# A two-layer graph network on one core: the two blocks of its first layer joined into one tile loop

## The chip, the core and the metric

The kernel runs on one core of a Trainium2 chip. Its engines are TensorE (PE; its weight loads are PEld), VectorE (DVE), ScalarE (ACT), GpSimd (POOL) and SyncE (SP); 16 DMA engines move data. The metric is the time of one execution on the device in microseconds (us); the kernel before took 423.09 us, the median of three runs (422.86 to 423.53).

## What is computed

`x` has 1354 rows of 512 features, `adj` is a 0/1 matrix of 1354 x 1354 with a few entries in each row, and 10000 pairs of nodes carry scores. Two layers follow each other.

```python
def layer0(x, adj, pairs, Wq, bq, Wk, bk):
    q = (x[sub] @ Wq.T + bq).reshape(-1, 8, 64); k = (x[obj] @ Wk.T + bk).reshape(-1, 8, 64)
    scores = zeros(8, n, n); scores[:, sub, obj] = (q * k).sum(-1) / 8
    scores = where(adj == 0, -inf, scores); scores[:, i, i] = 1e-7
    return softmax(scores, axis=2).sum(axis=0) / 8 @ x
x = layernorm(x + layer0(x, ...))

def layer1(x, adj, W, a1, a2, W1..b4):
    Wh = x @ W                                  # 8 heads of 64
    e = leaky_relu(Wh @ a1 + (Wh @ a2).T, 0.2)  # where adj > 0
    h = elu(softmax(e) @ Wh)
    return relu(relu(relu(h @ W1.T + b1) @ W2.T + b2) @ W3.T + b3) @ W4.T + b4
x = layernorm(x + layer1(x, ...))
```

Since few of the 10000 pairs meet an entry of `adj`, nearly every row of layer 0 is a plain mean of its neighbours' rows and its own; the rows of the at most 128 pairs that do meet one (the "slots") are computed separately and written over them.

## The kernel before

The 1354 rows are 11 tiles (`NT`) of 128, the last of 74. The program is three blocks; between two blocks all engines meet, and a flag in memory decides with which code they go on. With the data at hand the flags choose the sparse code.

The first block (`prep`, line 153) turns each tile of `adj` to bf16 (`mask_code`, L376), transposes it in 11 pieces on PE (`flip`, L462), copies the result out on ACT (`near0`, L251), cuts its diagonal out (L405), counts neighbours (`DG`, L469) and multiplies by `x`, which was split into three bf16 parts (33 products of 128x512, `mix`, L474). ACT keeps the sum (`keep_y`, L270) and its queue stores it. VectorE lists each row's neighbours (`neighbours`, L382 to L399), ACT makes the slot masks of layer 1 (`slots_of`, L281 to L285, with `slot_mask`, L513 to L517). VectorE also multiplies the weights by `a1` and `a2` (L438, L442) after all tiles. GpSimd fetches `adj` at the 10000 pairs with 79 indirect DMAs (L322). All of the transposed matrix (`near0T`) is kept, and two PSUM banks alternate for the sum.

The second block (`records`, line 707) scales and adds the residual and normalises rows in groups of four tiles (`norm`, L1094 to L1101; the inverse root is a power on GpSimd, L835), transposes each tile (`flip`, L947), projects it to a record of 528 values (`wh`, L952) and stores both. Between the tiles stand the steps of the slots in an order written out by hand: one-hot rows of the pairs (L1129), indices (L1133), four gathers (L851, L855), queries and keys (L1023), attention (L1170 to L1198), their own rows (L1203 to L1207) and their records. It ends with the table of gathers for layer 1 (L1212 to L1220), a test of the scores' spread (L1235 to L1248) and two scatters of the slots' rows (L864, L869).

The third block (`layer1_sparse`, line 1485) is layer 1 from the records. In all blocks the order on each engine is that of the text; semaphores tie the engines together. Scratch buffers are cut out of a few big ones that the blocks share.

```python
            for t in range(NT):                       # first block, TensorE
                if t + 1 < NT:
                    flip(t + 1, (t + 1) % 2)
                if t >= 1:
                    first_slots(t - 1)
                mix(t, t % 2)
```

## Time and profile before

| what | value |
|---|---|
| median of 3 runs | 423.09 us (422.86 to 423.53) |
| the profiled execution | 421.94 us, its span 420.2 us |
| PE, PEld | 309.6 us (74%), 187.0 us (45%) |
| DVE | 273.3 us (65%) |
| ACT | 152.5 us (36%) |
| POOL | 202.4 us (48%) |

The busy shares and the granted TensorE clock over the span, in 40 slices of 10.5 us (a digit is tenths, 9 is 90% or more):

```profile
PE   0107999999983298779998144688899999898830
DVE  5488766655691899567566236557686987875560
ACT  2192466656760255321233022033244343433200
POOL 2677778788772200400001068878787787000100
PEclk9999999999988578989999655878899999999985
```

The first block fills slices 0 to 12, the second 13 to 22, the third the rest. A row of the trace in time order has the start in us, the duration, the engine and line, the operation, what it writes and reads, how many were merged, and in brackets how long the engine had been idle before and what ended that.

### The profile page before, as it was taken

To read this page: it belongs to the slowest core of one execution; us is meant where nothing else is said; L and a number is where in the kernel's file an instruction comes from. 1 tells how busy PE (TensorE), PEld (TensorE's weight loads), DVE (VectorE), ACT (ScalarE), POOL (GpSimd) and SP (SyncE) were. 2 spreads that over 40 slices of the span, in tenths; PEclk is the share of its full clock that TensorE was granted. 3 is DMA by queue.
4 is the path that set the end of the run, shared out by engine and by line. 5 is a ranking of instruction groups with operands and counts; after the bars stand their busy time and mean duration, and the time that the engine had idled before them with its cause. 6 is when DMAs were issued, how large, how long until landed. Compare 5 with 4: busy or idle time off the path is not lost. (4 is left out here: it accounts for less than half of the span.)

```text
span 420.2 us, 5453 instructions
## 1 busy us (share of the span) xinstructions
PE 309.6 (74%) x1907; PEld 187.0 (45%) x1907; DVE 273.3 (65%) x610; ACT 152.5 (36%) x299; POOL 202.4 (48%) x172
## 2 busy tenths in 40 slices
PE   0107999999983298779998144688899999898830
PEld 0103555555531277555786023333464556564310
DVE  5488766655691899567566236557686987875560
ACT  2192466656760255321233022033244343433200
POOL 2677778788772200400001068878787787000100
PEclk9999999999988578989999655878899999999985
DMA  8822343433100723441221155675656655100221
GB/s 284 213 60 66 102 169 98 128 123 97 43 27 15 250 82 122 159 133 50 101 101 40 35 120 155 200 202 156 186 168 174 172 158 171 30 25 17 102 111 55
DMA packets 28699, 49.37 MB, mean 118 GB/s; under 512 B 11779, under 2 KB 12816, under 8 KB 28662
## 3 DMA queue, kind: packets, MB, share of 16 engines
q1 hardware_dynamic: 18778, 27.11, 20.0%
q0 software_dynamic: 8192, 18.96, 16.8%
q10 hardware_dynamic: 1692, 2.85, 1.9%
q8 instruction: 18, 0.29, 0.3%
q14 instruction: 19, 0.16, 0.1%
HBM read 37.60 MB, written 11.71 MB: 117 GB/s over the span
## 5 line engine op out<-in xcount | busy, mean ns | idle before, releaser
L322 POOL DMA_INDIRECT wqk<-in_adj,eidx x79 | 93.5, 1184 | 31.7 <-issue 23.8
L1566 POOL DMA_INDIRECT qk<-node_records,nbr x46 | 67.8, 1473 | 14.8 <-issue 13.9
L474 PE MATMUL TP<-featT,qk 128*128 128x512 bf16 x242 | 57.2, 395 | 0.0
L1797 PE MATMUL Zg<-qk,nodes 128*128 128x512 f32 x92 | 47.0, 666 | 5.5 <-DVE qk L1685 5.5
L952 PE MATMUL s_WP<-wcat,featT 128*128 128x264 f32 x176 | 45.8, 408 | 0.7 <-ACT featT L881 0.7
L952 PEld LDWEIGHTS s_WP<-wcat,featT 128*128 128x128 f32 x176 | 34.0, 200 | 7.6 <-issue 1.4
L474 PEld LDWEIGHTS TP<-featT,qk 128*128 128x128 bf16 x242 | 23.6, 101 | 28.4 <-issue 4.4
L1797 PEld LDWEIGHTS Zg<-qk,nodes 128*128 128x128 f32 x92 | 19.4, 214 | 28.1 <-issue 21.9
L462 PE MATMUL MT<-identb,work 128*128 128x128 bf16 x121 | 9.7, 236 | 27.0 <-DVE work L376 17.7
L474 PE MATMUL TP<-qk 128*128 128x512 bf16 x121 | 27.9, 379 | 0.0
L376 DVE TENSOR_SCALAR work<-work 128x1354 bf16<-128x1354 f32 (+1 forms) x11 | 10.1, 917 | 26.3 <-DMA work<-in_adj 19.1
L1566 POOL DMA_INDIRECT work<-node_records,nbr x18 | 23.6, 1313 | 5.5 <-issue 5.5
L1685 DVE TENSOR_TENSOR qk<-qk,nodes 128x3072 f32<-128x3072 f32 (+1 forms) x8 | 25.7, 3217 | 0.0
L1574 POOL TENSOR_TENSOR stat<-stat,nodes 128x8 f32<-128x8 f32 (+1 forms) x2 | 2.5, 1264 | 48.2 <-DVE stat L1711 48.2
L1598 ACT ACTIVATE work<-MPg,bias 128x256 f32<-128x256 f32 (+1 forms) x25 | 12.2, 496 | 33.5 <-PE MPg L1764 33.4
L835 POOL TENSOR_TENSOR stat<-stat,work 128x4 f32<-128x4 f32 (+1 forms) x3 | 3.0, 984 | 42.1 <-DVE stat L1082 42.1
L462 PEld LDWEIGHTS MT<-identb,work 128*128 128x128 bf16 x121 | 8.5, 106 | 29.2 <-DVE work L376 17.7
L1832 PE MATMUL OPg<-w4T,work 128*128 128x512 f32 x44 | 19.9, 597 | 1.2 <-ACT work L1598 1.2
L1764 PE MATMUL MPg<-qk,w1T 128*128 128x256 f32 (+1 forms) x80 | 19.9, 402 | 0.7 <-ACT qk L1605 0.7
L390 DVE MAX8 cand<-wqk 128x8 f32<-128x339 f32 (+3 forms) x44 | 19.2, 500 | 0.4
L1797 PE MATMUL Zg<-work,nodes 128*128 128x512 f32 x36 | 17.7, 646 | 1.7 <-DVE work L1685 1.7
L270 ACT COPY x<-TP 128x512 f32<-128x512 f32 x11 | 6.5, 586 | 33.8 <-PE TP L474 33.8
(320 smaller groups left out, 583.0 us busy)
## 6 DMA issues: line engine op xcount, KB each, us to landing
work<-in_adj SPq DMA_DIRECT2D x10, 677.0 KB
adj_x_rows<-x ACTq DMA_DIRECT2D x10, 256.0 KB
x_rows<-x SPq DMA_DIRECT2D x10, 256.0 KB
node_records<-nodes SPq DMA_DIRECT2D x10, 256.0 KB
x<-x_rows SPq DMA_DIRECT2D x10, 256.0 KB, 3.9
nodes<-in_x SPq DMA_DIRECT2D x2, 1024.0 KB, 7.0
out<-x SPq DMA_DIRECT2D x1, 2048.0 KB
wqk<-in_adj,eidx POOLq DMA_INDIRECT x79
```

Source lines behind the costliest of these rows:

```text
L322: nc.gpsimd.indirect_dma_start(out=got[:, c:c + 1], out_offset=None, in_=adj.rearrange("a (b k) -> (a b) k", k=1), in_offset=bass.Indirect ...
L376: nc.vector.tensor_scalar(codet[t % 2][0:rows, 0:N], adjt[t % 2][0:rows, :], 1.0, None, ALU.is_equal).then_inc(code_ready, 1)
L390: top = nc.vector.max(cand[0:rows, 8 * k:8 * k + 8], keys[0:rows, c0:c1])
L462: last = nc.tensor.transpose(MT[k][:, j * P:(j + 1) * P], codet[k][:, j * P:(j + 1) * P], identb[:, :])
L474: last = nc.tensor.matmul(TP[:, k, :], near0T[:, j, t * P:(t + 1) * P], xpart[n][:, j, :], start=(j == 0 and n == 0), stop=(j == NT - 1 an ...
L952: last = nc.tensor.matmul(bank[:, 0:HR], rows[:, f, :], wcat[:, f, half * HR:(half + 1) * HR], start=(f == 0), stop=(f == FT - 1))
L1566: nc.gpsimd.indirect_dma_start(out=G[t % 3][:, c, :], out_offset=None, in_=v["rec_dram"], in_offset=bass.IndirectOffsetOnAxis(ap=nbr[:, t, ...
L1598: nc.scalar.activation(dst, MP[:, m[0] % 2, 0:w], ACT.Relu, bias=bias[:, b:b + 1]).then_inc(mm_used, 1)
L1685: TT(g[:, 0:n], g[:, 0:n], wgt[t % 2][:, 0:n].rearrange("p c (h d) -> p c h d", d=1) .to_broadcast([P, n, HEADS, DK]), ALU.mult).then_inc( ...
L1764: last = nc.tensor.matmul(MP[:, m[0] % 2, 0:w], l, r, start=(n == 0), stop=(n == len(terms) - 1))
L1797: last = nc.tensor.matmul(Z[:, t % 2, :], slots[t % 2][:, c, :], G[t % 3][:, c, 0:D], start=(c == 0), stop=(c == chunks(t) - 1))
L1832: last = nc.tensor.matmul(OP[:, t % 2, :], o3[:, f, j * P:(j + 1) * P], w4T[:, f, :], start=(f == 0), stop=(f == 1))
```

## The change

The first and the second block become one block, `front`, with one loop over the tiles. Step s of that loop multiplies tile s and, between its products, finishes tile s - 1: it adds the residual, normalises, transposes, projects and stores it. This is done before the first flag is known; that flag is gone, its test (the count of slots) is folded into the second one, and where the one flag that is left says no, the whole of both layers is computed anew by the dense code. The third block keeps its instructions but has buffers of its own, a memset of the last tile's pad rows, and SP waits for it.

In detail: `mix` writes one PSUM bank `Y` and not two, and `near0` is two buffers instead of the whole matrix. The scale by the degree goes into the normalisation (`degree`, `epsrow`), which is per tile: VectorE computes mean and variance, ACT a square root (`normalise`), VectorE the reciprocal with one Newton step (`finish_norm`), ACT the scaling (`apply`); the powers on GpSimd are gone. A record leaves in one DMA of 528 columns. The slots' steps stand at fixed places of the loop: Wq and Wk turned at s = 4, columns at 6, one-hots and indices at 7, gathered rows and queries at 8, scores at 9, shares at 10. The one-hots are made in ten pieces of 8 columns (`CC`), all operands bf16, in two buffers, where there were five of 16 in four buffers with one operand fp32. `a1` and `a2` are applied between the neighbours of tiles 0 and 1. The first load is the first tile of `adj`.

```diff
-        prep(nc, sem, v)
-        (flag,) = load_flag(nc, flags[0:1, 0:1])
-        with nc.If(flag == 1):
-            records(nc, sparse_sem, v, True)
-        with nc.Else():
-            ...
+        front(nc, sem, v)
         (flag,) = load_flag(nc, flags[0:1, 1:2])
```

TensorE's part:

```diff
+            def first_slots(t):
+                pe.wait_ge(count_ready, t + 1)
+                if t >= 1:
+                    pe.wait_ge(u_ready, t)
+                    pe.wait_ge(y_kept, t)
+            ...
+            for s in range(NT + 1):
+                if s + 1 < NT:
+                    flip(s + 1)
+                if s < NT:
+                    first_slots(s)
+                    degrees(s)
+                    mix(s, 0)
+                if s >= 1:
+                    turn_x(s - 1)
+                if s == 7:
+                    places()
+                if s == 8:
+                    turn_rows()
+                if s == 9:
+                    spread_scores()
+                if s < NT:
+                    mix(s, 1)
+                    mix(s, 2)
+                if s == 8:
+                    queries()
+                if s == 4:
+                    pe.wait_ge(wq_in, 32)
+                    flip_blocks(nc, pe, qk_jobs, (PA, PB), ident, wqk_full, wqk_used)
+                if s == 7:
+                    pick()
+                if s >= 1:
+                    wh(s - 1)
+                ...
+                if s == 7:
+                    spread_keys()
+                    spread_unique()
+                if s == 9:
+                    own_rows()
+            make_tables()
```

ScalarE's part:

```diff
+            for s in range(NT + 1):
+                if s + 1 < NT:
+                    turn(s + 1)
+                if s >= 1:
+                    normalise(s - 1)
+                    apply(s - 1)
+                    keep_flip(s - 1)
+                if s == 4:
+                    keep_blocks(nc, act, qk_jobs, (PA, PB), wqk_full, wqk_used)
+                ...
+                if s < NT:
+                    slots_of(s)
+                    degree(s)
+                    keep_y(s)
+                if s == 9:
+                    act.wait_ge(args_ready, 1)
+                    nc.scalar.activation(t8[:, :, :], t8[:, :, :], ACT.Exp)
+                    nc.scalar.activation(ex3, ex3, ACT.Exp).then_inc(exp_ready, 1)
+                if s >= 1:
+                    record(s - 1)
```

VectorE's part:

```diff
+            neighbours(0)
+            weight_sums()
+            neighbours(1)
+            for s in range(NT + 1):
+                if s >= 1:
+                    residual(s - 1)
+                if s == 7:
+                    column_sums()
+                if s == 8:
+                    same_rows()
+                if s == 9:
+                    attend()
+                if s == 10:
+                    shares()
+                if s + 2 < NT:
+                    mask_code(s + 2)
+                if s >= 1:
+                    finish_norm(s - 1)
+                if s + 1 < NT:
+                    cut_diagonal(s + 1)
+                if s + 2 < NT:
+                    neighbours(s + 2)
+                if s == 6:
+                    meet()
+                if s == 7:
+                    one_hots()
+                    slot_ends()
+                    unique_slots()
+                if s == 9:
+                    top_scores()
```

TensorE before, one tile of the first block: `codet` (here in `work`) transposed to `MT`, the mask sums `TP<-count`, the degrees `DG`, and the 33 products into `TP`; and one tile of the second block, transposed to `s_TP` and projected to `s_WP`.

```order
L462 MATMUL MT<-identb,work 128x128 [waits near0_ready,code_ready]
L462 MATMUL MT<-identb,work 128x128 x10
L482 MATMUL TP<-count,before 128x1 [waits spanned,count_ready]
L469 MATMUL DG<-onesb,qk 128x1 [waits y_used,diag_off]
L469 MATMUL DG<-onesb,qk 128x1 x10
...
L952 MATMUL s_WP<-wcat,featT 128x264 [waits s_wh_used,s_tp_used]
L952 MATMUL s_WP<-wcat,featT 128x264 x3
L947 MATMUL s_TP<-ident,x 128x128 [waits s_tp_used,s_normed]
L947 MATMUL s_TP<-ident,x 128x128 x3
L952 MATMUL s_WP<-wcat,featT 128x264 x4
```

The same engine now, one step of the loop (`FMI` takes mask sums and degrees, `FY` the products, `WP` the transposed rows and the record).

```order
L553 MATMUL MT<-identb,codet 128x128 [waits f_near0_ready,f_code_ready]
L553 MATMUL MT<-identb,codet 128x128 x10
L561 MATMUL FMI<-count,before 128x1 [waits f_y_kept,f_u_ready,f_count_ready]
L566 MATMUL FMI<-onesb,near 128x1 [waits f_diag_off]
L566 MATMUL FMI<-onesb,near 128x1 x10
L575 MATMUL FY<-mlpn,near 128x512 x11
L585 MATMUL WP<-ident,nodes 128x128 [waits f_rec_ready,f_normed]
L585 MATMUL WP<-ident,nodes 128x128 x3
L575 MATMUL FY<-xmid,near 128x512 x11
L575 MATMUL FY<-xlo,near 128x512 x11
L591 MATMUL WP<-wcat,xT 128x264 [waits f_tx_used]
L591 MATMUL WP<-wcat,xT 128x264 x7
```

The transposes and the projection of tile s - 1 stand among and behind the products of tile s, and two waits are new there: for the residual of the tile before (`u_ready`) ahead of the degrees, and for its normalised rows (`normed`) ahead of the transposes.

ScalarE now, one step of the loop, from the copy of the transposed mask to the record of the tile before.

```order
L441 COPY near<-MT 128x1408 [waits f_y_full,f_flipped]
L454 ACTIVATE dev<-stat 128x1 [waits f_var_ready]
L458 ACTIVATE nodes<-nodes,stat 128x512 [waits f_norm_ready]
L463 COPY xT<-WP 128x512 [waits f_tx_full]
L468 COPY ell<-FMI 128x1 [waits f_deg_full]
...
L1053 ACTIVATE dist<-number,span 128x768 [waits f_masks_made,f_spanned]
L1055 ACTIVATE dist<-dist,span 128x768 [waits f_masks_made]
L1057 ACTIVATE slotT<-dist 128x768 [waits f_masks_made]
...
L482 COPY ybuf<-FY 128x512 [waits f_u_ready,f_y_out0,f_y_full]
L485 DMA adj_x_rows<-ybuf 128x512 [waits f_y_kept]
L488 COPY recb<-WP 128x264 [waits f_wh_full]
```

Before, this engine copied the mask, made the slot masks and kept the sum in the first block (L251, L281, L513 to L517, L270), and had the scaling and the record (L877, L881 to L886) in the second.

VectorE now, ahead of the loop: the last split of `x`, the neighbours of tile 0 (`keys`, `cand`, `ell`), the weights' products with `a1` and `a2` (`turned`, `wcat`), and the neighbours of tile 1.

```order
L966 TENSOR_TENSOR xlo<-rest,xmid 128x512 [waits f_mid_ready] x2
L795 SCALAR_TENSOR_TENSOR keys,allsum<-adjt,revn 128x1354
L799 MAX cand<-keys 128x8 [waits f_key_ready]
...
L945 TENSOR_TENSOR turned<-wcat,w4T 128x512 [waits f_a_in,f_wcat_in]
L945 TENSOR_TENSOR turned<-wcat,w4T 128x512 x7
L948 TENSOR_REDUCE wcat<-turned 128x4x8 [waits f_prods_ready] x2
L795 SCALAR_TENSOR_TENSOR keys,allsum<-adjt,revn 128x1354 [waits f_kept]
```

The two groups at L945 and L948 stood behind the last tile (L438, L442) and are now ahead of the second.

## Rows read from the trace of the kernel before

**Rows 1.** Time order, TensorE, one tile of the first block.

```profile
101.81 0.78 PE L462 MATMUL MT<-identb,work 128*128 128x128 bf16 x11
102.90 4.91 PE L474 MATMUL TP<-featT,qk 128*128 128x512 bf16 x22
```

**Rows 2.** Time order, TensorE, transposes of two neighbouring tiles of the second block.

```profile
202.96 0.60 PE L947 MATMUL s_TP<-ident,x 128*128 128x128 f32 x4
...
206.96 0.60 PE L947 MATMUL s_TP<-ident,x 128*128 128x128 f32 x4
```

**Rows 3.** Time order, VectorE, the start and the weights.

```profile
16.71 0.96 DVE L376 TENSOR_SCALAR work<-work 128x1354 bf16<-128x1354 f32 x1 [5.40 <-DMA work<-in_adj]
...
34.77 1.56 DVE L382 SCALAR_TENSOR_TENSOR wqk<-work,wqk 128x1354 f32<-128x1354 f32 x1
...
39.01 0.08 DVE L399 DVE_READ_ACCUMULATOR there<-ell,ones 128x1 f32 x1
...
118.21 4.90 DVE L438 TENSOR_TENSOR work<-wcat,w4T 128x512 f32<-128x512 f32 x8
...
123.03 4.47 DVE L442 TENSOR_REDUCE wcat<-work 128x32 f32<-128x2048 f32 x2
```

**Rows 4.** Time order, TensorE, behind a pause in the first block.

```profile
120.20 0.35 PE L482 MATMUL TP<-count,before 128*128 128x1 f32 x2 [1.70 <-ACT span L285]
...
120.69 6.59 PE L474 MATMUL TP<-featT,qk 128*128 128x512 bf16 x22
```

**Rows 5.** Stretches: length, busy time by engine (PE, PEld, DVE, ACT, POOL), clock.

```profile
121.00:122.00 1.00, 1.00 (x4) 0.42 (x3) 1.00 (x3) 0.96 (x2) 1.00 (x1) 0.50 0.08 17
```

**Rows 6.** ScalarE by line and shape: total us, mean ns, idle before.

```profile
L251 ACT COPY qk<-MT 128x1408 bf16<-128x1408 bf16 x11 | 14.6, 1332 | 5.1 <-ACT x L270 3.6 <-PE MT L462 1.5
...
L534 ACT COPY wqk<-s_PB 128x512 f32<-128x512 f32 x4 | 2.3, 587 | 6.4 <-PE s_PB L526 6.4
...
L261 ACT ACT_TABLE_LOAD x1 | 1.3, 1283 | 1.9 <-DVE wqk L338 1.9
```

**Rows 7.** Time order, ScalarE, first and last instruction of one tile's slot mask.

```profile
104.23 0.17 ACT L281 COPY ell<-TP 128x1 f32<-128x1 f32 x1
...
106.84 0.84 ACT L517 ACTIVATE slotT<-work 128x768 bf16<-128x768 f32 x1
```

**Rows 8.** VectorE by line and shape: one-hots, and a product all in bf16.

```profile
L1129 DVE TENSOR_TENSOR qk<-qk,s_place 128x2048 bf16<-128x2048 f32 x2 | 4.5, 2288 | 0.0
...
L405 DVE TENSOR_TENSOR qk<-qk,offdiag 128x128 bf16<-128x128 bf16 x11 | 2.4, 220 | 5.7 <-ACT qk L251 5.7
```

**Rows 9.** TensorE by line and shape, 186 to 196 us: one of two such groups.

```profile
L1023 PE MATMUL s_PA<-wqk,featT 128*128 128x512 f32 x8 | 3.6, 592 | 0.0
```

**Rows 10.** Time order, VectorE, the slots' chain in the second block.

```profile
172.40 0.15 DVE L1133 TENSOR_REDUCE work<-s_PB 128x3 f32<-128x6 f32 x1
...
183.62 0.87 DVE L1160 TENSOR_SCALAR qk<-qk 128x1354 f32<-128x1354 f32 x1 [3.02 <-DMA qk<-in_adj,s_slotidx]
...
201.38 0.69 DVE L1178 TENSOR_TENSOR work<-s_PA,work 128x512 f32<-128x512 f32 x1 [2.08 <-PE s_PB L1031]
...
212.45 1.22 DVE L1188 TENSOR_REDUCE work<-work 128x8 f32<-128x1024 f32 x1 [5.07 <-ACT work L926]
...
215.62 0.49 DVE L1198 TENSOR_SCALAR featT<-featT,work 128x512 f32<-128x512 f32 x1
```

**Rows 11.** Time order, VectorE, the end of the second block.

```profile
222.37 0.28 DVE L1212 TENSOR_TENSOR work<-work,qk 128x66 f32<-128x66 f32 x1 [0.97 <-ACT qk L897]
...
231.18 0.31 DVE L1235 TENSOR_REDUCE work<-esd 128x8 f32<-128x96 f32 x1 [2.13 <-ACT esd L886]
...
234.91 0.15 DVE L1248 TENSOR_TENSOR flags<-work 1x1 int32<-1x1 f32 x1
```

**Rows 12.** Time order, first instructions of the second and the third block.

```profile
136.66 0.30 DVE L1107 TENSOR_SCALAR work<-deg 128x11 f32<-128x11 f32 x1 [4.69 <-PEq L175]
...
243.28 0.25 POOL L1560 IOTA nodes<- 128x128 f32 x1 [3.19 <-issue]
```

More of the change, by code:

```diff
@@ new lines, in dense_norm, with S, _, link @@
+def dense_norm(nc, sem, v):
+    x1, stat, small = v["x1"], v["stat"], v["small"]
+    with ExitStack() as ctx:
+        def S(name):
+            return sem(ctx, "dn_" + name)
+        stats = ctx.enter_context(nc.sbuf_tensor("stats0", [P, NT, 6], F32))
+        var_ready, dev_ready, chain = S("var_ready"), S("dev_ready"), S("chain")
+        block = ctx.enter_context(nc.Block())
+        @block.scalar
+        def _(act):
+            act.wait_ge(var_ready, 1)
+            nc.scalar.activation(stat[:, 2, :], stat[:, 1, :], ACT.Sqrt).then_inc(dev_ready, 1)
+        @block.vector
+        def _(dve):
+            links = [0]
+            def link(ins):
+                links[0] += 1
+                ins.then_inc(chain, 1)
+                dve.wait_ge(chain, links[0])
+            for t in range(NT):
+                link(nc.vector.bn_stats(stats[:, t, :], x1[:, t, :]))
+                link(nc.vector.bn_aggr(stat[:, 0:2, t], stats[:, t, :]))
+            layer_norm_scale(nc, dve, link, stat, var_ready, dev_ready, small[:, 0:NT])
+            for t in range(NT):
+                nc.vector.tensor_scalar(x1[:, t, :], x1[:, t, :], stat[:, 0, t:t + 1], stat[:, 3, t:t + 1],
+                                        ALU.subtract, ALU.mult)
@@ new lines, in load_x1, with front @@
+def load_x1(v, queue, x1_in, after=None):
+    for t in range(NT):
+        if after is not None:
+            queue.wait_ge(after, t + 1)
+        queue.dma_start(v["x1"][0:width(t), t, :], v["x1_dram"][t * P:t * P + width(t), :]).then_inc(x1_in[t], 16)
+def front(nc, sem, v):
+    adj, rel, x1_dram, rec_dram, y_dram = v["adj"], v["rel"], v["x1_dram"], v["rec_dram"], v["y_dram"]
+    x = v["x"]
+    slotT, wcat, bias, ident, before, ones, b4bc = (v[k] for k in (
+        "slotT", "wcat", "bias", "ident", "before", "ones", "b4bc"))
+    stat, esd, nbr, owner, eidx, small, flags = (v[k] for k in (
+        "stat", "esd", "nbr", "owner", "eidx", "small", "flags"))
+    W = KMAX + 2
+    HR = REC // 2
+    CC = 8
+    EC = [(c, min(CC, ECOLS - c)) for c in range(0, ECOLS, CC)]
+    SG = [(s, min(26, NT * CT - s)) for s in range(0, NT * CT, 26)]
+    W0 = 1.0 - 2.0 ** -23
@@ new lines, in front @@
+        vec = natural[:, :, :, :].rearrange("p a t d -> p (a t) d")
+        xs, xo, ys, xsT, xoT, bqbc, bkbc, prod = (vec[:, k, :] for k in range(8))
+        bqrow, bkrow = rest[0], rest[1]
+        recs = natural[:, :, :, :].rearrange("p a t d -> p (a t d)")[:, 0:REC]
+        table = adjt[0][:, 0:NT * CT * W].rearrange("p (s w) -> p s w", w=W)
+        column = keys[:, 0:NT * CT * KMAX].rearrange("p (s k) -> p s k", k=KMAX)
+        prods = turned[:, :, :, :]
+        abc = v["w4T"][:, :, :]
@@ new lines, in front @@
+        same, penal, keq, ub, eqm = (sb(n, [P, P]) for n in ("same", "penal", "keq", "ub", "eqm"))
+        c = sb("c", [P, 112])
+        sub, obj, used, key, dup, uniq, rep, cnt, deg, gain, far = (c[:, k:k + 1] for k in range(11))
+        mv = c[:, 12:16]
+        att, top, zsum, den = (c[:, 16 + 8 * k:24 + 8 * k] for k in range(4))
+        ex3 = c[:, 48:72].rearrange("p (k h) -> p k h", k=3)
+        fsum = c[:, 72:96].rearrange("p (k h) -> p k h", k=3)
+        f3 = c[:, 96:99]
+        sstats = c[:, 100:106]
@@ L225, in _ @@
             sp.dma_start(nodes[0:LAST, NFULL, :], x[NFULL * P:N, :]).then_inc(x_in[-1], 16)
-            for t in range(2):
-                load_adj(t, t, P)
+            load_adj(1)
             for t in range(FT):
@@ L511, in slot_mask @@
+def slot_mask(nc, act, slotT, span, number, dist, made, t):
     if t:
```

1522 lines of the change are left out of this document (682 added, 840 removed).

## The prediction

> **What bounds the kernel now.** I read the busy slices first: PE is full in the first block (slices 4 to 11), has holes in the second and is at 74% over all, so no single engine sets the span. Then the time order of each engine, tile by tile. In the first block a tile takes PE 1.09 us for the transposed mask, the mask sum and the degrees, and then 33 products, of which 22 take 4.91 us, so 11 take 2.4 and 22 in a row 4.7 after overlap: 8.2 us in all, PE never waiting [rows 1]. In the second block a tile takes PE 4.0 us where nothing of the slots stands between [rows 2], some 0.4 of it the four transposes and 3.6 the projection; the rest of that block is the slots' chain, which goes back and forth between VectorE, GpSimd's gathers and PE. The third block, 420.2 - 243.3 = 176.9 us, begins with GpSimd at 243.28 [rows 12] and keeps its instructions.
>
> So before: PE-bound from 35 to 128 us, a block boundary that left VectorE idle 4.69 us [rows 12], and 107 us of second block with about 70 us of PE work in it. Joined, 11 tiles x (8.2 + 4.0) = 134 us of PE work could be back to back. What decides is whether the other engines feed it, since PE's order is fixed in the text.
>
> **The change part by part.** All times are us from the start; M(t) is when PE has done the last product of tile t.
>
> *Start.* VectorE's first mask waited 5.40 for `adj` [rows 3], now loaded first. It gains that, pays about 1.4 for four operations that come ahead, and some 1.5 because ScalarE copies the first transposed mask sooner, ahead of the splits. Its splitting of `x` ended at 34.8 [rows 3]; I take 32.3. But PE's first products now wait behind the neighbours of tile 0 (`first_slots(0)` stands ahead of `mix(0)`), 4.3 us (34.77 to 39.1) [rows 3]: they start at 37.4, not 35.7. After a pause 22 products took 6.59 in place of 4.91, at a granted clock of 0.50, the level of 1.2 GHz, behind 1.70 without work [rows 4, 5]; I charge 1.7 for each such restart. M(0) = 37.4 + 7.1 + 1.5 = 46.
>
> *The second tile waits for VectorE.* Between count 0 and residual 0 VectorE has the weights' products and sums, 9.3 us (118.21 to 127.5) [rows 3], the neighbours of tiles 1 and 2, 8.6, and a mask and a diagonal, 1.2 [rows 3, 8]. 36.7 + 19.1 = 55.8. PE's degrees of tile 1 wait for `u_ready`, one pass over 512 columns later, 56.6: ten us of PE idle that the first block did not have. Then 0.8 for sum and degrees, 11 products at the low clock 3.8, transposes 0.5, 22 products 4.7: M(1) = 66.3.
>
> *A plain tile.* From M(t) PE projects tile t - 1 (3.6) and transposes the next mask (0.8). ScalarE has meanwhile kept the sum and the record and copies the mask (0.2 of latency and 1.33 [rows 6]), takes the root (0.25); VectorE makes the inverse in five small steps (1.05, 0.2 each by the spacing of such steps); ScalarE scales and shifts 512 columns (0.9, from the 0.59 of a copy [rows 6] with two operands by row and latency). PE transposes (0.45) and does the 22 products left (4.7). Sum 13.2. PE's own work is 12.2, so it waits 0.9 to 1.0 a tile at `normed`. ScalarE is near the limit as well: transposed rows 0.6, slot mask 3.5 (104.23 to 107.7) [rows 7], degree 0.5 reach the end of the products just in time. VectorE is not: residual and statistics 1.9, mask 0.95, inverse 1.05, diagonal 0.2, neighbours 4.3 [rows 3]: 8.4. M(4) = 66.3 + 3 x 13.2 = 105.9.
>
> *Wq and Wk.* PE turns them behind the products of tile 4 and ScalarE's eight copies (0.59 each [rows 6], 0.65 with the handover) stand ahead of its slot mask: 5.9 + 3.5 + 0.5 + 0.6 = 10.4 until the sum of tile 4 is kept, where a plain tile needs 0.8. Root and inverse follow, and M(5) = M(4) + 20.9 with half a restart = 126.8, M(6) = 140.0. GpSimd's 79 fetches end near 132 as before; their test stands at about 137 on VectorE, so they are hidden; under 5 us of slack.
>
> *One-hots.* Ten pieces of 1024 elements. The old ones ran at 2288 ns for 2048 with one fp32 operand, 1.1 ns an element, which would give 11.5 for all ten; the one product all in bf16 took 220 ns for 128 elements [rows 8]. Two buffers wait for PE, which is at its products until M(6) + 14.2. I take 0.65 a piece and an end H = M(6) + 19.7; at the old rate H = M(6) + 23.9. The Trainium skill, "VectorE: DVE Perf Modes", section "What auto-detection actually checks", says that a two-source operation doubles its rate when every tensor is 16-bit with unit step; by it all ten pieces take 6. The bf16 row agrees with that.
>
> *Indices to gathered rows.* Before, 11.2 us went from the index (172.40) to the use of the fourth gathered row (183.62) [rows 10]; with three in place of four, 1.3 less. Behind it VectorE has 2.6 of row work, the last mask 1.7 with its memset, and only then the inverse of tile 7, on which PE's transposes wait: PE stands 6.9. H to M(8): 22.8 and a restart 1.7. M(8) = 184.2.
>
> *Queries, scores, shares.* Two groups of 3.6, 3.43 apiece in a row, 6.9 [rows 9], behind M(8), projection 3.6, then two tiles. VectorE's scores and shares take 14.7 from 201.38 to 216.1, 5.07 of it waiting for the exponential [rows 10]; now the exponential needs a table load, 1283 ns [rows 6], since the roots loaded another table: scores 6.0, load and exponentials 2.0, shares 3.7. PE waits 3.8 for them in `own_rows` (restart 1.7). M(10) = M(8) + 38.0 + 1.7 = 223.9. The Trainium skill speaks against mixing the two functions ("ScalarE: Activation LUTs", "What ACT_TABLE_LOAD costs"): it counts 2.66 us a switch with the drain. By that M(10) would be an estimated 1.4 later; the row has 1283 ns alone and the case shows no second load.
>
> *The end.* The last tile has no products to hide under: projection, record, root, inverse, transposes, projection again take 11.6, three tables with their copies 5.6 to M(10) + 17.2; only then ScalarE takes the slots' root, and their rows follow at 18.8. VectorE's table and test, 12.7 from 222.37 to 235.1 less 2.13 of waiting [rows 11], come behind it: 10.6. With 0.2 for the extra step the flag is at M(10) + 29.6, and two restarts add 3.4: 256.9. The boundary lies between 0 and 4.7 (VectorE's idle time at the first one [rows 12]); I take 3, as here too nothing else is late: 259.9. In the third block the one table load fits between the slot copy and the arguments, and the pad memset in the wait for the records: 0.
>
> Sum: 259.9 + 176.9 = 436.8 of span, against 420.2. The profiled execution lies 1.7 above its span and 1.2 below the median, so 438.5; I say 438, some 3.6% slower. The removed boundary and 8 us of norms are won; lost are 14 at the start, 8 at Wq and Wk, 17 at the one-hots and gathers, and the serial end.
>
> **Rivals.**
> - *The clock stays low in every tile.* The wait of 0.9 at `normed` is followed by products at 1.2 GHz, 1.7 more a tile, in six more tiles: +10, 448. For it: 1.70 without work was enough [rows 4, 5]. Against: the waits here are half of that.
> - *The comparison is not doubled* because one operand is broadcast: H later by 4.2, 442.
> - *Faster: PE stays bound.* If ScalarE and VectorE finish the norm of tile t - 1 inside the first 11 products and the slots' steps lie beside them, PE's work from M(1) is 9 x 12.2 and 18 for the slots: M(10) = 194, the end 409. It decides if the chain from the projection to `normed` is shorter than 3.6 + 0.8 + 0.3 + 2.4 = 7.1 and VectorE at tile 7 is not ahead of PE's wait. For it: no engine but PE is above 70% of its tile time. Against: every step on that chain has its row, and they add to 8.1.
> - *The restarts cost nothing, the boundary 0:* 7.6 and 3 less, 428.
>
> **Chances.** Forecast 0.50 (430 to 446), clock 0.13, comparison 0.11, restarts 0.10, PE-bound 0.12, and 0.04 for no change. The range 420 to 450 leaves out most of the PE-bound case and the far end of the clock's. Under 0.2% a measurement of this kernel cannot tell from no change. Faster 0.12, within 0.04, slower 0.84.
>
> **What would show it.** Right: PE idle some 10 us between the products of tiles 0 and 1; steps of 13.2 between products with a wait of 0.9 for ScalarE's scaling; a long wait for it at tile 8, one for `gain` at 10; two table loads of 1.28 around the exponential; the third block beginning near 260. Wrong: steps at 12.2, or a third block that starts before 243, or one that is longer than 177.

## The result and the profile after

The changed kernel takes 448.25 us (median of 4 runs, 446.50 to 451.27); the kernel before, run beside it, 423.31 (4 runs). The ratio is 1.058, with a 95% interval of 1.054 to 1.062: slower by 25 us. 438 had been forecast, with a range of 420 to 450 and one half of the chances on 430 to 446. The profiled execution took 447.14, against 438.5 in the working.

The top of the page of the changed kernel: span, TensorE's busy time and its busy tenths in 40 slices of 11.1 us.

```profile
span 444.2 us, 5477 instructions
PE 321.5 (72%) x1896; PEld 195.1 (44%) x1907; DVE 271.5 (61%) x653; ACT 163.5 (37%) x346; POOL 196.8 (44%) x167
PE   0118399999799984997966623767889999898840
```

Counted from 0, TensorE is nearly full in slices 5 to 14 (55 to 166 us) but for the stretch of Wq and Wk (slice 10), as the join intended, and thin at the start, around 170 and from 222 to 266. The sum of the prediction against this execution (M(t) is when TensorE has done the last product of tile t):

| point | worked out | measured |
|---|---|---|
| M(0), M(1) | 46, 66.3 | 43.2, 63.5 |
| a plain tile | 13.2 | 13.17 |
| M(4), M(5), M(6) | 105.9, 126.8, 140.0 | 103.0, 122.8, 136.0 |
| one-hots done | 159.7 | 156.5 |
| M(8), M(10) | 184.2, 223.9 | 182.4, 222.0 |
| flag known | 256.9 | 256.3 |
| third block begins | 259.9 | 263.7 |
| third block | 176.9 | 180.5 |
| around the span | 1.7 | 2.9 |

TensorE in time order (start, length, what, and in brackets the time without work before it), at the second tile, in a plain tile, behind the one-hots, and at the places where it waits later:

```profile
47.72 0.95 PE L553 MATMUL MT<-identb,codet 128*128 128x128 bf16 x11 [4.37 <-DVE codet L784]
52.80 0.55 PE L561 MATMUL FMI<-count,before 128*128 128x1 f32 x2 [4.13 <-DVE there L808]
...
63.49 3.72 PE L591 MATMUL WP<-wcat,xT 128*128 128x264 f32 x16
...
71.41 0.66 PE L585 MATMUL WP<-ident,nodes 128*128 128x128 f32 x4 [0.74 <-ACT nodes L458]
...
76.65 3.72 PE L591 MATMUL WP<-wcat,xT 128*128 128x264 f32 x16
...
156.50 5.95 PE L591 MATMUL WP<-wcat,xT 128*128 128x264 f32 x16
...
174.81 1.12 PE L585 MATMUL WP<-ident,nodes 128*128 128x128 f32 x4 [6.60 <-ACT nodes L458]
...
211.55 1.62 PE L657 MATMUL FPA<-natural,eqm 128*128 128x512 f32 x2 [3.66 <-DVE natural L924]
...
230.19 6.65 PE L591 MATMUL WP<-wcat,xT 128*128 128x264 f32 x16 [0.67 <-ACT xT L463]
...
245.62 5.77 PE L591 MATMUL WP<-wcat,natural 128*128 128x264 f32 x16 [0.68 <-ACT natural L542]
```

The second tile waits 4.37 for the next mask and 4.13 more. The second wait is put down to the neighbours (`there`), but those of tile 1 had ended at 46.9; what came last is the residual of tile 0, by VectorE's row

```profile
51.95 0.74 DVE L813 SCALAR_TENSOR_TENSOR nodes<-nodes,scale,ybuf 128x512 f32<-128x512 f32 x1
```

which ends at 52.69, 0.11 ahead of TensorE's start. Both waits stand behind the weights' sums and the neighbours in VectorE's queue. A plain tile has one wait, 0.74, for ScalarE's scaling. From projection to projection it is 76.65 - 63.49 = 13.16, where the prediction had read 8.2 from [rows 1] and 4.0 from [rows 2] for the two parts. The waits of 6.60 and 3.66 are the two that were forecast as 6.9 and 3.8. The same 16 products of a projection take 3.72 in a tile and 5.77 to 6.65 behind the pauses of the end. The one at 156.50 takes 5.95 with no pause over 0.31 ahead of it, behind the 79 narrow products (6 columns each) that pick the one-hots.

The one-hots (VectorE by line and shape), and the two table loads (ScalarE by line), which answer to [rows 8] and [rows 6]:

```profile
L850 DVE TENSOR_TENSOR hot<-nums,placeb 128x1024 bf16<-128x1024 bf16 x9 | 5.9, 690 | 1.6 <-PE FPB L618 1.3
```

```profile
L531 ACT ACT_TABLE_LOAD x1 | 1.3, 1283 | 0.4 <-ACT ybuf L482 0.4
L454 ACT ACT_TABLE_LOAD x1 | 1.3, 1283 | 0.0
```

The boundary, which was taken as 3 us, is where the most was lost against the sum. VectorE's and GpSimd's rows in time order, then the drain with which each engine ends the block (lengths in ns, start in us):

```profile
256.11 0.15 DVE L1046 TENSOR_TENSOR flags<-cnt 1x1 int32<-1x1 f32 x1
263.72 0.24 POOL L1537 IOTA g_rows<- 128x128 f32 x1 [9.75 <-POOLq L204]
```

```profile
L204 POOLq DRAIN  x1: 7103/7103/7103, 255.7 to 255.7; - x1
L204 DVEq DRAIN  x1: 168/168/168, 256.1 to 256.1; - x1
```

GpSimd has issued nothing since its second scatter (252.97 to 253.97), yet its drain lasts from 255.7 to 262.8, and all engines wait for it. In the kernel before the same drain, at the end of the second block, took 0.55:

```profile
L772 POOLq DRAIN  x1: 553/553/553, 241.6 to 241.6; - x1
```

### The profile page after: what moved, and what is told of

Read it like the earlier page. It is cut to its first block and busy times, and to the rows that moved or that the text cites. A ratio compares the mean times of both kernels' runs of the same rounds, so it can differ in the third digit from the quotient of the medians.

```text
span 444.2 us, 5477 instructions
## 1 busy us (share of the span) xinstructions
PE 321.5 (72%) x1896; PEld 195.1 (44%) x1907; DVE 271.5 (61%) x653; ACT 163.5 (37%) x346; POOL 196.8 (44%) x167
## 5 line engine op out<-in xcount | busy, mean ns | idle before, releaser
L395 POOL DMA_INDIRECT got<-in_adj,eidx x79 | 92.1, 1166 | 30.0 <-issue 23.6
L1543 POOL DMA_INDIRECT g_G<-node_records,nbr x64 | 89.7, 1402 | 23.0 <-issue 18.8
L1776 PE MATMUL Zg<-g_G,g_slots 128*128 128x512 f32 x128 | 63.0, 645 | 4.3 <-DVE g_G L1663 4.3
L591 PE MATMUL WP<-wcat,xT 128*128 128x264 f32 x176 | 46.1, 420 | 0.7 <-ACT xT L463 0.7
L1776 PEld LDWEIGHTS Zg<-g_G,g_slots 128*128 128x128 f32 x128 | 26.1, 207 | 34.5 <-issue 29.1
L591 PEld LDWEIGHTS WP<-wcat,xT 128*128 128x128 f32 x176 | 36.7, 210 | 9.1 <-ACT xT L463 1.0
L1663 DVE TENSOR_TENSOR g_G<-g_G,g_wgt 128x3072 f32<-128x3072 f32 (+1 forms) x11 | 35.8, 3254 | 0.0
L575 PE MATMUL FY<-mlpn,near 128*128 128x512 bf16 x111 | 30.6, 429 | 1.1 <-issue 0.5
L575 PE MATMUL FY<-xmid,near 128*128 128x512 bf16 x120 | 28.1, 381 | 0.1
L575 PE MATMUL FY<-xlo,near 128*128 128x512 bf16 x121 | 27.9, 379 | 0.0
```

Source lines behind the costliest of these rows:

```text
L395: nc.gpsimd.indirect_dma_start(out=got[:, e:e + 1], out_offset=None, in_=adj.rearrange("a (b k) -> (a b) k", k=1), in_offset=bass.Indirect ...
L575: last = nc.tensor.matmul(Y[:, :], near0[t % 2][:, j, :], xpart[n][:, j, :], start=(j == 0 and n == 0), stop=(j == NT - 1 and n == 2))
L591: last = nc.tensor.matmul(WP[:, half, 0:HR], rows[:, f, :], wcat[:, f, half * HR:(half + 1) * HR], start=(f == 0), stop=(f == FT - 1))
L1543: nc.gpsimd.indirect_dma_start(out=G[t % 3][:, c, :], out_offset=None, in_=v["rec_dram"], in_offset=bass.IndirectOffsetOnAxis(ap=nbr[:, t, ...
L1663: TT(g[:, 0:n], g[:, 0:n], wgt[t % 2][:, 0:n, :].rearrange("p c (h d) -> p c h d", d=1) .to_broadcast([P, n, HEADS, DK]), ALU.mult).then_i ...
L1776: last = nc.tensor.matmul(Z[:, t % 2, :], slots[t % 2][:, c, :], G[t % 3][:, c, 0:D], start=(c == 0), stop=(c == chunks(t) - 1))
```

## The experiments

Each is the changed kernel with the edit shown; the last but one adds to the one ahead of it, and the last is the kernel before. The points of each profile are compared with those of the changed kernel; ratios are to the kernel before, on the same chip.

**The drain behind the gathers.**

```diff
             rows_of(adjrow[:, :], adj, 0, row_in)
+            nc.gpsimd.drain()
             pool.wait_ge(y_out[0], 16 * ((NT + 1) // 2))
```

> One instruction added on GpSimd: a drain behind the three gathers of the slots' rows (near 161 us), where the engine has nothing to do until 229. Theory A: the drain that ends a block costs by the number of indirect transfers since the last drain. The two traces show 0.55 us behind 6 of them, 6.2 behind 64, 7.1 behind 85: some 0.083 each. Then the added drain takes 82 x 0.083 = 6.8 us unseen, the one at the flag 3 x 0.083 = 0.25 to 0.6, the third block starts 6.5 us sooner (257.2 in place of 263.7) and the kernel takes 441.7. Theory B: the 7.1 us belong to what stands just ahead of the drain (two scatters and their landing) or to the boundary itself: the drain at the flag stays at 7, and the time at 448.

440.86 us, ratio 1.039 (1.030 to 1.047). The added drain and the one at the end of the block:

```profile
L414 POOLq DRAIN  x1: 10787/10787/10787, 158.6 to 158.6; - x1
```

```profile
L204 POOLq DRAIN  x1: 299/299/299, 255.2 to 255.2; - x1
```

The last drain falls from 7.10 to 0.30, the third block begins at 256.9 in place of 263.7, and nothing ahead of it moves by more than 0.3. Theory A holds, B falls. The added drain is recorded from 158.6, before the last of the three gathers is issued (160.4 + 1.0), and ends at 169.4: 8 us behind it, near the 6.8 expected.

**The drain amid the gathers.**

```diff
+                if e == 39:
+                    nc.gpsimd.drain()
```

> The same drain, but ahead of the 40th of the 79 gathers of the edges. Theory A (0.083 us for each indirect transfer since the last drain): 39 x 0.083 = 3.2 us in the middle of the gathers, which then end 3.2 us later, inside their slack, and 46 x 0.083 = 3.8 at the flag: 3.3 less than the changed kernel, 445. Theory C (a drain costs some 7 us behind any long row of gathers, whatever their number, and little if one has been made before): the drain at the flag under 1 us, 442. Theory B (it belongs to the boundary): 7.1 at the flag, 448 or more.

447.17 us, ratio 1.051 (1.043 to 1.060).

```profile
L204 POOLq DRAIN  x1: 3729/3729/3729, 258.8 to 258.8; - x1
```

The edit stands behind the 40th gather, not ahead of it, so 45 transfers are left (39 and 6), not 46. 3.73 us behind 45 is 0.083 each: the cost goes by the number since the last drain (A), not by whether one was made (C) or by the boundary (B). What A did not foresee is the price in the middle: the last gather is issued at 135.3 in place of 127.5, 7.8 later and not 3.2, so VectorE's test of the edges holds the tiles (M(7) is 2.3 later) and the flag comes at 259.6. The gain of 3.4 at the end went there.

**The weights' sums later.**

```diff
             neighbours(0)
-            weight_sums()
             neighbours(1)
...
                     cut_diagonal(s + 1)
+                if s == 1:
+                    weight_sums()
                 if s + 2 < NT:
                     neighbours(s + 2)
```

> VectorE's products and sums for the weights (9.2 us) moved from ahead of the neighbours of tile 1 to behind the diagonal of tile 2, ahead of the neighbours of tile 3. Theory A (VectorE's queue holds TensorE between the products of tiles 0 and 1, and what is won stays won): the neighbours of tile 2 end at 42.6 in place of 52.0, M(1) comes 8 us sooner (55.4), the projection of tile 0 then waits 2.5 for the sums, M(2) is 5.5 sooner (71.1) and the end too: 442.7. Rival (the gathers of the edges, which end near 129 us in both, set when the slots' chain can begin): M(6) is 5.5 sooner but the one-hots begin when they did, and the time stays within 2 us of 448.

445.21 us, ratio 1.047 (1.038 to 1.055). M(1) comes at 56.1, 7.4 sooner, but then:

```profile
59.45 3.80 PE L591 MATMUL WP<-wcat,xT 128*128 128x264 f32 x16 [3.17 <-DVE wcat L948]
```

M(2) is 3.2 sooner (5.5 expected), M(8) 2.3, the flag 1.6. VectorE's queue was the cause of the wait, but the sums now hold the projection of tile 0, which reads them, and with the neighbours of tile 3 they hold the next residual. VectorE waits 3.63 for the gathers (last one issued at 126.9), but TensorE does not: from M(6) to M(7) it is 13.6 in both kernels. The rival's reason falls, though most of the gain was lost, and the time, 3 us below the changed kernel's, is neither theory's.

**The slots' sets behind the inverse.**

```diff
                 TT(same[:, :], eqm[:, :], PB[:, 0:P], ALU.mult).then_inc(ub_used, 1)
+
+            def slot_sets():
                 dve.wait_ge(ub_used, 1)
...
                     cut_diagonal(s + 1)
+                if s == 8:
+                    slot_sets()
```

> Of the slots' sets on VectorE at tile 8 all but the first product (which frees the bank) moved behind the inverse and the diagonal: 4.8 us of work, two passes over a row of adj among it, no longer ahead of the inverse of tile 7. Theory A (TensorE's wait of 6.60 at the transposes of tile 7 is this queue): they start at 170.1 in place of 174.8, M(8) is 4.7 sooner and the time 443.5. Rival (another wait takes its place: ScalarE's copies of the turned rows, the neighbours of tile 10, or the scores, which need the sets): M(8) sooner, but M(10) and the time by less than 1.5: 447 or more.

441.62 us, ratio 1.040 (1.032 to 1.049).

```profile
168.65 0.82 PE L585 MATMUL WP<-ident,nodes 128*128 128x128 f32 x4 [1.97 <-ACT nodes L458]
```

The wait falls from 6.60 to 1.97, M(8) is 6.0 sooner and the flag 6.3. This profile runs 1.0 ahead already at M(1), ahead of the edit, so about 5 are the edit's. (It is the fastest of the four runs, 437.18, and 3.3 of its gain lie in the third block; the median gains 6.6.) Theory A holds; the queue of small steps on VectorE was the wait.

**One operand of the comparison in fp32.**

```diff
-                link(TS(placeb[:, 0:ECOLS], place[:, :], -1.0, None, ALU.add))
+                link(TS(place[:, :], place[:, :], -1.0, None, ALU.add))
...
-                    at = placeb[:, c0:c0 + w].rearrange("p (s k) -> p s k", s=1).to_broadcast([EROWS, P, w])
+                    at = place[:, c0:c0 + w].rearrange("p (s k) -> p s k", s=1).to_broadcast([EROWS, P, w])
```

> The places of the edges compared in fp32 in place of bf16 (one of the two sources of the ten one-hot pieces; the numbers and the result stay bf16). Theory A (the pieces run at the doubled rate only because every operand has 16 bits): 0.69 us a piece becomes 1.13 (the rate of the old pieces, 2288 ns for 2048 elements), the last piece ends 4.4 later, the flag and the time come 4 later: 452. Rival (the smaller piece or the layout makes the rate, not the type): 0.69 stays and the time with it, 448.

450.36 us, ratio 1.062 (1.053 to 1.071).

```profile
L850 DVE TENSOR_TENSOR hot<-nums,place 128x1024 bf16<-128x1024 bf16 x9 | 10.4, 1219 | 0.1
```

1219 ns in place of 690: the rate does hang on both operands, as the Trainium skill ("VectorE: DVE Perf Modes", section "What auto-detection actually checks") has it. (The row names only the first source's type.) But the flag comes 2.4 later, not 4 (2.8 if counted from M(6), which this profile reaches 0.4 sooner): the doubled pieces run ahead of TensorE's picks and wait 1.3 for them, the undoubled ones do not.

**The own rows later.**

```diff
-                if s == 9:
+                if s == 10:
                     own_rows()
```

> TensorE's product of the slots' own rows moved from behind the projection of tile 8 to behind that of tile 9. Theory A (only part of the wait goes: the inverse of tile 9 is late behind the same shares on VectorE, so the transposes of tile 9 wait some 3 us in its place): M(10) 2.5 sooner, the product then costs 1.0 behind it: 446 to 447. Rival (the wait of 3.66 and its restart go whole): M(10) 5 sooner, the time 443.

446.42 us, ratio 1.052 (1.043 to 1.061).

```profile
214.01 0.66 PE L585 MATMUL WP<-ident,nodes 128*128 128x128 f32 x4 [3.58 <-ACT nodes L458]
214.50 4.22 PE L575 MATMUL FY<-xmid,near 128*128 128x512 bf16 x11
```

The wait of 3.66 has moved to the transposes of tile 9 as 3.58, and the 11 products behind it take 4.22 in place of 2.54. M(10) is 1.1 sooner, the flag 1.2. Theory A, if with less gain than its 2.5.

**The end reordered.**

```diff
             sp.wait_ge(y_full, NT)
+            sp.wait_ge(ys_in, 16)
             load_dense_weights(v, sp, w_in)
```

with the slots' root, transposes and their copy ahead of the tables, and the lone rows' test ahead of the slots' rows.

> The serial end reordered: the third block's weights are fetched behind the gather of the slots' aggregated rows in place of beside it; the slots' root, their transposes and the copy of these go ahead of the three tables; VectorE's test of the lone rows goes ahead of the slots' rows. Theory A (the flag waits for the slots' record, which the tables and the root hold up): the gather lands in 4 to 5 us in place of 8.3, the projection of the slots starts near 242.5 in place of 245.6, and VectorE's slots and test end near 252.5 in place of 256.3: 444.5. Rival (the pair of tables and VectorE's 6.6 us on them set the flag, and the third block waits for its late weights): less than 1.5 gained, 447 or more.

449.0 us, ratio 1.057 (1.048 to 1.066): nothing gained. The flag comes 0.4 sooner (255.8), and the third block takes 182.9 in place of 180.5. TensorE in time order:

```profile
239.21 1.11 PE L714 MATMUL FPA<-ident,natural 128*128 128x128 f32 x4 [2.69 <-DVE natural L940]
...
245.31 5.68 PE L593 MATMUL WP<-wcat,natural 128*128 128x264 f32 x16
```

The gather landed in 6.8 us in place of 8.3 (the stores of rows and records run beside it), so TensorE now waits for the slots' rows ahead of the tables in place of behind them, and the projection begins 0.3 sooner, still at the low clock. Theory A falls, and so does the late weights' part in the rival: TensorE turns them 0.14 us behind the start of the block, as in the changed kernel (0.17). By these rows the gather and the clock hold the flag more than the order does; the clock's part is tested below, the gather's is not.

**Six edits together.** The first drain, the sets, the own rows and the end as above; ScalarE's copies of Wq and Wk behind `keep_y(4)`; and

```diff
+                if s == 1:
+                    weight_sums()
+                    neighbours(2)
```

> All together: the drain behind the slots' gathers, the slots' sets behind the inverse of tile 7, the own rows behind tile 9, the reordered end, the eight copies of Wq and Wk on ScalarE behind the sum of tile 4 is kept, and the weights' products and sums behind the first residual, with the neighbours of tile 2 behind them. Theory A (they add, as each removes its own wait on one chain): 6.6 + 6.5 (start) + 6 + 1.5 + 3.8 + 1.5 = 26 less than the changed kernel, 422, level with the kernel before. Rival (the gathers of the edges end at 129.5 whatever comes sooner, and hold the test of the edges, on which VectorE waits 3 to 4 us, so the start's gain is lost): 427 to 429.

434.35 us (427.96 to 439.09), ratio 1.027 (1.017 to 1.038). The four runs lie wide apart, and the profile is of the fastest: its 427.96 would fit the rival's 427 to 429, the median fits neither theory. Third block at 247.6. Of the start's gain nothing is left, M(2) is 76.4 as in the changed kernel, but not through the gathers: the sums ended at 58.1, and two neighbours stood ahead of the next residual.

```profile
58.20 5.49 PE L594 MATMUL WP<-wcat,xT 128*128 128x264 f32 x16 [3.17 <-DVE wcat L953]
...
67.29 0.35 PE L564 MATMUL FMI<-count,before 128*128 128x1 f32 x2 [2.99 <-DVE there L811]
```

**Unread products in two waits.**

```diff
+                if s == NT:
+                    pe.wait_ge(y_kept, NT)
+                    for j in range(11):
+                        nc.tensor.matmul(Y[:, :], near0[0][:, j, :], xpart[1][:, j, :], start=True, stop=True)
```

and eight more behind the tables.

> Products whose result nobody reads are added on TensorE in two of its waits at the serial end: 11 ahead of the transposes of tile 10 (a wait of 2.97 us) and 8 behind the tables (a wait of 2.09), each 0.22 us at full speed. Theory A (the two projections behind these waits take 6.65 and 5.77 us in place of 3.72 only since the granted clock fell while TensorE had nothing to do): with the waits filled both take about 3.7, the flag comes 5 sooner, 443. Rival (the low clock there does not come from these two waits, or the filling delays what stands behind it): the projections stay above 5 or start later by what they win, and the time stays within 1 us of 448.

442.46 us, ratio 1.044 (1.038 to 1.050).

```profile
227.03 2.54 PE L686 MATMUL FY<-xmid,near 128*128 128x512 bf16 x11
...
231.49 3.83 PE L591 MATMUL WP<-wcat,xT 128*128 128x264 f32 x16 [0.67 <-ACT xT L463]
...
243.74 3.83 PE L591 MATMUL WP<-wcat,natural 128*128 128x264 f32 x16 [0.68 <-ACT natural L542]
```

Both projections take 3.83 in place of 6.65 and 5.77, and M(10) to the flag is 29.5 in place of 34.2. The granted clock in the stretch 230 to 236 us, first in this kernel, then in the changed one:

```profile
230.00:236.00 6.00, 5.16 (x54) 4.31 (x55) 0.95 (x2) 1.34 (x5) 0.99 (x1) 1.00 0.73 204
```

```profile
230.00:236.00 6.00, 5.81 (x13) 4.54 (x14) 0.00 (x0) 0.14 (x1) 0.00 (x0) 0.51 0.90 265
```

So it was the clock, 1.2 against 2.4 GHz, and the wait ahead of it had cost more than its 2.97 us. The length of a wait alone does not tell what follows: behind 3.17 us the projection took 3.80 in the run with the weights' sums moved and 5.49 in the one with six edits, at a granted clock of 1.00 (59 to 63 us) and 0.72 (58 to 64 us). The Trainium skill, "TensorE: Matmul & The Clock Gate", section "Part 1: The HAM clock gate (the "warmup" mystery)", says that "the default state is throttled, and activity releases the throttle"; these two rows agree.

**The waits rearranged.** The weights' products now lie in VectorE's wait for the first sum and their sums behind the first residual, with one neighbour a tile:

```diff
+                if s == 0:
+                    weight_sums()
+                if s == 1:
+                    sum_prods()
+                if 1 <= s and s + 1 < NT:
+                    neighbours(s + 1)
```

with the drain, the sets, the own rows, the copies, the spreads ahead of `wh(6)`, `meet()` one tile later, the root and the lone test sooner, and the 11 unread products.

> The joined kernel with its waits rearranged: the drain behind the slots' gathers; the weights' eight products in VectorE's wait for the first sum, their sums behind the first residual, the neighbours of each tile one tile later; the slots' sets behind the inverse of tile 7 and TensorE's two spreads of the slots ahead of the projection of tile 6; the test of the gathered edges one tile later; the copies of Wq and Wk behind the sum of tile 4; the own rows behind tile 9; the slots' root ahead of the second table's copy, the lone rows' test ahead of the slots' rows; 11 unread products in the wait at tile 10. Theory A (the waits that the changed kernel shows are worth what they last): M(2) near 68.5 in place of 76.7, M(8) near 166, M(10) near 203, the flag near 236 and the third block at 237, so 237 + 177 to 180.5 + 2.5 = 416 to 420: below the kernel before. Rival (the end of the gathers at 129 now holds the tiles, and each wait taken away is followed by another): M(8) 172 or later, the third block at 243 or later, 424 to 428, no better than before.

422.95 us (12 runs, 419.80 to 424.89), ratio 0.997 (0.994 to 1.000): level with the kernel before. M(2) is 68.3 (68.5 expected), M(8) 167.1, M(10) 206.2 (203), the flag 237.0 and the third block 237.9. The plain tiles run 8.3 sooner and the gathers hold nothing: the first is theory A's. The profiled execution, the fastest of the twelve, took 419.80 (third block 179.0, 3.0 around the span) and lies in A's range; the median is 3 above it, and no profile shows where the other runs spend that. Two waits were left:

```profile
199.42 1.12 PE L587 MATMUL WP<-ident,nodes 128*128 128x128 f32 x4 [4.07 <-ACT nodes L459]
...
226.86 5.28 PE L593 MATMUL WP<-wcat,natural 128*128 128x264 f32 x16 [0.68 <-ACT natural L544]
```

**And these two.** Added to the last kernel: `shares()` goes behind `finish_norm(9)`, and 9 and 3 unread products ahead of the third table and the slots' projection.

> Two more waits of the last kernel taken: at tile 10 VectorE's inverse of tile 9 goes ahead of the slots' shares (TensorE waited 4.07 us for it and then ran 11 products in 3.63 in place of 2.54), and 12 more unread products fill TensorE's waits between the second and third table and ahead of the slots' projection (5.28 us at the low clock, 3.8 at the full one). Theory A (both are on the one chain to the flag): M(10) at 202.7 in place of 206.2, the flag at 232 in place of 237.0, the time 418, 1.3% or more below the kernel before. Rival (VectorE's shares, now later, hold the own rows and the slots' rows behind them; the gather of the aggregated rows sets the root and so the flag): the flag at 235 or later and the time 421 or more, no better than before by what can be measured.

415.87 us (6 runs, 413.09 to 418.35), ratio 0.983 (0.980 to 0.987): 1.7% faster than the kernel before. M(10) 202.2, the flag 231.4, the third block at 232.3.

```profile
196.93 0.66 PE L587 MATMUL WP<-ident,nodes 128*128 128x128 f32 x4 [1.60 <-ACT nodes L459]
...
222.53 3.83 PE L593 MATMUL WP<-wcat,natural 128*128 128x264 f32 x16
```

Theory A holds. Joined, the two blocks can end 11 us sooner than apart (232.3 against 243.28 of [rows 12]), but not in the order in which the change put them. The kernel before was not given the same edits, unread products among them, so this is not what joining alone is worth.

**The kernel before, again.**

> The kernel before, unchanged, profiled again, since its third block and that of the changed kernel differed by 3.6 us (176.9 against 180.5) though their instructions are the same. Theory A (the block has two lengths of its own, 177 and 180 to 181, in either kernel, by where the long waits among its 64 gathers fall; the kernel before shows spans near 420 and near 424 at the same instructions): a profile with a span of 423 or more has a third block of 180 or more and starts it at 243.3 as before. Rival (the longer third block comes with the joined kernel's buffers): the third block has 177 in any run of the kernel before, and a span of 423 has its surplus ahead of 243.

424.84 us, ratio 1.002 (0.997 to 1.006). The profiled execution has a span of 421.6, short of the 423 for which theory A was stated.

```profile
244.88 0.25 POOL L1560 IOTA nodes<- 128x128 f32 x1 [3.19 <-issue]
```

Its third block takes 421.6 - 244.9 = 176.7, as in the first profile (176.9), and the surplus lies ahead of it: that speaks for the rival. But of the joined kernels the one with the sets moved has 177.2 and the one with six edits 177.3, the others 178.5 to 182.9, all with the same buffers. So the buffers alone do not make it. What the lengths go with is where the long ones among the block's 64 gathers fall, as theory A had it. In the four profiles of about 177 the 49th gather takes 3.3 to 3.4 us, and the last begins 110.5 to 110.7 behind the block's start; in the others the 48th takes 4.1, and the last begins at 111.7 to 112.6. In the changed kernel that is 1.2 of the 3.6 us, and what places the long gathers stays open.

## Why the prediction was right or wrong

The way and the size were right (438 in the sum, 448.25 measured, inside 420 to 450), and most of the mechanism with them; two terms at the end of the sum failed, and the time fell outside 430 to 446. That it equals the 448 of the rival with a low clock in every tile is chance, as that rival's mechanism did not occur. The flag, 0.6 from the forecast, is in part luck too: M(10) came 1.9 sooner and the end took 34.2 for 33.0. And the sum is for a profiled execution: the 1.2 us to the median, which it names, were not added. Of its signs one of being wrong came true, a third block longer than 177.

- *Start:* the mechanism was right, the residual behind VectorE's queue, and the sum 2.8 too late: the splits of `x` ended at 29.2, not 32.3, so that tile 0 was sooner, and TensorE's waiting was 8.5 us, not ten, in two pieces, since the next mask is late as well.
- *Plain tile:* 13.2 against 13.17, wait 0.74 for 0.9 to 1.0. The 11 products behind that wait take 2.54, as the next 11 do, so the clock stayed at its full level and the rival of a low clock in every tile falls.
- *Wq and Wk:* 19.8 against 20.9; the half restart did not come. The waits among the eight turns are 0.2 each, and behind those of 1.46 for the residual and 0.84 for the scaling the products ran at their full rate.
- *One-hots:* M(6) + 20.5 against 19.7; doubled as taken. The rival is refuted by the row of 690 ns and by the fp32 run; its price of 4.2 was too high, 2.4 to 2.8 measured. The row of 220 ns for 128 elements [rows 8] shows the doubled rate only beside the same size in fp32, which the prediction did not show:

```profile
L1140 DVE TENSOR_TENSOR work<-before,ident 128x128 f32<-128x128 f32 x1 | 0.3, 292 | 0.8 <-PE s_PA L1004 0.8
```

- *Slots:* the waits of 6.60 and 3.66 for 6.9 and 3.8 are named and sized right, and so are the two table loads of 1.28. Yet from the one-hots to M(8) it was 25.9 for 24.5. The projection at 156.50 ran in part at the low clock (a mean granted clock of 0.65 from 156 to 163 us), 2.2 us longer than in a tile, and VectorE's queue stood behind it, as the spread of the slots (`FPA`) is TensorE's next work:

```profile
162.91 0.35 DVE L862 SCALAR_TENSOR_TENSOR keq<-FPA,c,ub 128x128 f32<-128x128 f32 x1 [5.17 <-PE FPA L624]
```

  The Trainium skill's 2.66 us a load ("ScalarE: Activation LUTs", "What ACT_TABLE_LOAD costs") is not borne out: the activation starts 0.02 behind the end of the load, 1.30 in all.
- *Restarts:* the size was off. 1.7 came from 22 bf16 products at the low clock [rows 4]; a projection of 16 fp32 products loses 2.1 to 2.9. The rival in which restarts cost nothing falls with the unread products, but a charge for each pause is wrong as well: behind one of 1.46 here, and of 3.17 in the run with the weights' sums moved, TensorE lost 0.1 us or less.
- *The boundary failed:* "I take 3, as here too nothing else is late". GpSimd's drain was late. The range 0 to 4.7 came from VectorE's idle time at the first boundary, where ScalarE's wait for its last store ended at 135.7, in the same moment as GpSimd's drain. This is the record of that drain, from when the queue took it up until it ended, 6.5 us behind the last of the 79 gathers (129.18), and ScalarE's:

```profile
L175 POOLq DRAIN  x1: 23698/23698/23698, 112.0 to 112.0; - x1
L175 ACTq DRAIN  x1: 8/8/8, 135.7 to 135.7; - x1
```

  So the gathers' drain was out of sight there, the prediction did not count it, and now it falls behind the flag. 256.26 to 263.72 are 7.5; with the drain moved it is 0.9. The second boundary of the kernel before, the one that stays, would have warned: from the flag [rows 11] to the third block [rows 12] it took 8.2, waiting for the scatter of the records, issued at 239.10.
- *The third block failed:* 180.5 for 176.9, though its instructions are the same. The last of its 64 gathers comes 1.2 later, and TensorE's clock falls once more (the stretches 106 to 136 us from the block's start, first of the changed kernel, then of the kernel before):

```profile
370.00:400.00 30.00, 28.00 (x166) 18.09 (x163) 22.29 (x45) 10.11 (x20) 5.54 (x6) 0.94 0.24 63
```

```profile
350.00:380.00 30.00, 28.78 (x140) 17.36 (x139) 22.60 (x45) 11.60 (x23) 4.41 (x5) 1.00 0.24 63
```

  What places the long gathers is not explained, nor are the 2.9 around the span (1.7 before).

The misses add up: -0.6 at the flag, +4.5 at the boundary, +3.6 in the third block, +1.2 around it, together the 8.6 between 438.5 and 447.14 (rounded). Against the kernel before, the 25.2 us (447.14 - 421.94) are 21.2 until the flag (256.26 against 234.91 + 0.15, [rows 11]), -0.8 from there to the third block (7.5 against 8.2), 3.6 and 1.2: the slower start, the slots' chain and the serial end, which the prediction named, make the loss, and with them rearranged the flag came at 237.0 and 231.4; the drain costs no more than the boundary did before, it is a gain that was booked and did not come.

## What to carry over

When blocks are joined, look at what each engine did unseen at the boundary that goes: here GpSimd's drain after 79 gathers lay beside ScalarE's wait for its last store, and came back behind the flag. A wait on TensorE should be priced with the slower work that may stand behind it, from the rows and not by its length, and short fillers can be cheaper than the wait. Work that is moved off one wait needs a place inside its own deadline: in one place the weights' sums kept 3.2 at M(2) of the 7.4 us won at M(1), in another nothing, and 8.3 once their products lay in an idle stretch.

## What the hardware showed

- GpSimd's drain costs by the indirect transfers since the last one: 0.30 us after 3, 0.55 after 6, 3.73 after 45, 6.2 after 64 (the end of the third block), 7.10 after 85; and at the first boundary of the kernel before it ended 6.5 us behind the last of 79. That is 0.08 to 0.1 us each, and it can be paid where the engine is idle. Amid a row of gathers it made the last one 7.8 us later.
- ScalarE's table load and a function behind it follow each other in 1.30 us, with no more around them.
- 11 unread products of 0.22 us ahead of a projection made it 2.8 us shorter (6.65 to 3.83). The low clock also came behind 79 products of 6 columns with gaps of at most 0.31 us: the projection there took 5.95 for 3.72.
